# Last context's softmax sums over a DMA round trip, and expert rows gathered by adding

**Profiler page.** The page is one execution under the profiler, slowest core; times in us unless marked ns, Lnnn a source line. Parts: engine busy times, 40 slices in busy tenths (PEclk is TensorE's granted clock), DMA queues, the critical chain, the costliest instruction groups (busy, mean ns, idle before and its releaser), DMA issues.

```text
span 687.2 us, 14199 instructions
## 1 busy us (share of the span) xinstructions
PE 649.0 (94%) x4656; PEld 382.2 (56%) x4656; DVE 543.4 (79%) x962; ACT 445.6 (65%) x539; POOL 418.3 (61%) x489
## 2 busy tenths in 40 slices
PE   3788999998999999999999999999999999898995
PEld 2645555555555655555545654565456444555995
DVE  5976979895979798988888898979897969473445
ACT  2406777776586867676767667676767676575454
POOL 7479554888358754776478636863586975443003
PEclk9959999999999999999999999999999999998899
DMA  9336071343527251816090718161815120012012
GB/s 243 56 105 71 12 72 48 97 70 34 59 58 106 57 60 43 121 44 73 28 137 27 91 27 129 35 91 27 120 45 137 29 46 28 0 41 58 2 42 59
DMA packets 81978, 45.18 MB, mean 66 GB/s; under 512 B 65058, under 2 KB 75362, under 8 KB 81946
## 3 DMA queue, kind: packets, MB, share of 16 engines
q1 hardware_dynamic: 80936, 43.85, 37.3%
q0 software_dynamic: 448, 0.80, 0.4%
q10 hardware_dynamic: 562, 0.10, 0.1%
HBM read 28.73 MB, written 2.52 MB: 45 GB/s over the span
## 4 chain that ended last, share of the span: by engine, by line
PE 69%; DVE 7%; POOL 7%; issue 6%; DMA 5%; ACT 3%; POOLq 0%; SPq 0%; DVEq 0%; ACTq 0%
PE S L1448 25%; PE A L1468 24%; PE X L1507 10%; DVE PP L1105 2%; DMA zTh<-z_hi 2%; DMA raw<-ctx_dram 1%; DVE mx L1171 1%; PE X L1517 1%; DVE st L965 1%; PE A L1392 1%; DMA early<-xs_scratch 1%; POOL xs_scratch L703 1%; POOL z_lo L533 1%; PE X L1533 1%; PE X L1534 1%
## 5 line engine op out<-in xcount | busy, mean ns | idle before, releaser
L812 ACT ACTIVATE S<-S,mb 125x896 f32<-125x896 f32 x192 | 187.6, 977 | 161.2 <-PE S L1448 159.0
L1105 DVE TENSOR_TENSOR PP<-S,PP 125x896 f16<-125x896 f32 x192 | 208.3, 1085 | 55.8 <-ACT PP L817 55.8
L1171 DVE TENSOR_REDUCE mx<-X 128x1 f32<-128x500 f32 x336 | 215.6, 671 | 26.6 <-PE X L1507 20.6
L1468 PE MATMUL A<-PP,z_hi 125*128 125x448 f16 x768 | 208.8, 353 | 0.1
L817 ACT ACTIVATE PP<-S 125x896 f16<-125x896 f32 x192 | 175.7, 915 | 5.6
L1507 PE MATMUL X<-zTh,qh 128*128 128x500 f16 x336 | 130.3, 393 | 12.3 <-DVE mx L1171 7.9
L1468 PE MATMUL A<-PP,z_lo 125*128 125x448 f16 x384 | 124.0, 354 | 0.0
L1468 PEld LDWEIGHTS A<-PP,z_hi 125*128 125x128 f16 x768 | 75.2, 98 | 70.8 <-issue 0.9
L1448 PE MATMUL S<-qh,zTh 128*128 128x448 f16 x384 | 104.9, 355 | 2.5 <-DVE PP L1105 2.5
L1448 PE MATMUL S<-qh,zTl 128*128 128x448 f16 x384 | 104.4, 354 | 0.0
L1448 PE MATMUL S<-ql,zTh 128*128 128x448 f16 x384 | 104.4, 353 | 0.0
(11 more groups left out here) (259 smaller groups left out, 939.4 us busy)
## 6 DMA issues: line engine op xcount, KB each, us to landing
raw<-ctx_dram SPq DMA_DIRECT2D x14, 750.0 KB
Rb<-r_scratch SPq DMA_DIRECT2D x15, 448.0 KB, 3.6
wst<-in_w_dram SPq DMA_DIRECT2D x16, 256.0 KB
w<-in_w_dram SPq DMA_DIRECT2D x8, 256.0 KB
raw<-ctx_dram SPq DMA_DIRECT2D x2, 672.0 KB
early<-in_Wkv_dram SPq DMA_DIRECT2D x2, 512.0 KB, 9.8
xs_scratch<-Wo_s SPq DMA_DIRECT2D x1, 784.0 KB, 5.8
ys_scratch<-raw SPq DMA_DIRECT2D x3, 224.0 KB, 2.5
```

Of the source, the lines that this page charges most:

```text
L812: act.activation(s, s, ACT.Exp, bias=mb[:, p, c:c + 1]).then_inc(e_done, 1)
L1105: dve.tensor_tensor(Pl[:, k, :].rearrange("p (a r) -> p a r", a=2), S[0:CK, 2 * (c % 2):2 * (c % 2) + 2, 0:HR], Ph[:, k, :].rearrange("p ( ...
L1171: dve.reduce_max(mx4[:, np_].rearrange("q k t -> q (k t)")[:, j:j + 1], X[:, j % 2, 0:KB], AX).then_inc(mx_red, 1)
L1468: ins = mm(A[:, a, 0:HR], z[:, p, c, :], q[:, k, a * HR:(a + 1) * HR], start=(c == 0 and n < 2), stop=(c == NC - 1 and n >= 4))
```

**Timings so far.**

| what | before |
|---|---|
| median of three runs | 689.22 us |
| the profiled execution's own time, its span | 688.98 us, 687.2 us |
| PE, DVE, ACT, POOL busy | 94%, 79%, 65%, 61% of the span |
| the last context's values end (A copied from) | 628.75 us |
| first unit matmul on TensorE | 630.36 us |
| `totals` on TensorE; `shares` on TensorE | 631.56 to 637.62; 638.72 to 641.56 us |
| projection of the last context on TensorE | 648.35 to 651.03 us |
| last eviction of the units starts; last ys store lands, first gather | 668.82; 671.44 us |
| seven gathers issued, every 1.24 us | 671.44 to 679.93 us |
| last output DMA issued, end | 683.36, 687.2 us |

**Reference program.**

```python
# x (16,56,128), ctx (16,1500,128); 16 heads of 64, 8 experts with F = 512
xa = cross_attention(LN(x), ctx)      # scores over 1500 keys and one null key, softmax, values, Wo, LN
x  = x + tanh(g_xattn) * xa
t  = LN(x)                            # 896 tokens
e  = argmax(t @ wr + br)              # one expert of 8 for each token
y  = gelu(t @ w1[e] + b1[e]) @ w2[e] + b2[e]
out = x + tanh(g_ffn) * y
```

**Modification.** The last context takes the same round trip as the others: row to S7, sum on GpSimd, reciprocal on VectorE, DRAM, Rb, `normalise` on GpSimd. `totals`, `shares`, `divide`, `an_hi`, `an_lo` are gone. The projection moves from after unit 3 to after unit 6, the token tile's transpose from after unit 7 to after unit 11. The transposed load of the tokens is split in two halves; units 0 to 6 need the first only. TensorE's loading of the 14 expert numbers moves into chunk 9 of context 15 (`choose`). In the steps that route the first seven tiles, token transposes move from chunk 10 to 11 of context 14, the router from chunk 11 to chunk 0 of context 15, the choice on VectorE from chunk 0 to 1. The evictions of the units multiply by the gate, and the gathers add into x_s in the DMA, so VectorE's `finish` over seven tiles is gone; four tiles of output are sent after four gathers, the other three after the last.

```diff
@@ -332,7 +324,7 @@
-        U_Y, U_TOK = 3, 7
+        U_Y, U_TOK = 6, 11
         def flags(b):
...
@@ -470,17 +461,30 @@
             b = B
             sp.wait_ge(xs_out, 16 * ND)
-            sp.dma_start_transpose(xsT, xs_dram[:, :]).then_inc(xs_in, 16)
+            for h in range(2):
+                rows_ = slice(h * NS // 2, (h + 1) * NS // 2)
+                sp.dma_start_transpose(xsT[:, :, rows_], xs_dram[rows_, :]).then_inc(xs_in[h], 16)
+            sp.wait_ge(a_copied, b)
+            sp.wait_ge(a2_copied, b)
+            sp.wait_ge(tot_done, b - 1)
+            sp.dma_start(S7[:, :], Af[0:1, :].rearrange("o (r t) -> o r t", t=RT)).then_inc(s7_in, 16)
+            sp.wait_ge(r_done, b)
+            sp.dma_start(r_dram[0, :].rearrange("(r t) -> r t", t=RT), R7[:, :]).then_inc(r_out, 16)
+            sp.wait_ge(r_out, 16 * b)
+            sp.wait_ge(an_done, b - 1)
+            sp.dma_start(Rb[:, :], r_dram[0:1, :].partition_broadcast(128)).then_inc(rb_in, 16)
             ys_v = ys_dram.rearrange("(j p) d -> p j d", p=TT)
             for g in range(4):
                 js = slice(4 * g, min(4 * g + 4, NU))
                 sp.wait_ge(ev_done, g + 1)
                 sp.dma_start(ys_v[:, js, :], ysl[:, js, :]).then_inc(ys_out, 16)
+            sp.wait_ge(yg_in[0], 16 * GT)
+            sp.dma_start(out_v[:, 0:GT, :], x_s[:, 0:GT, :]).then_inc(out_done, 16)
             sp.wait_ge(fin_done, 1)
-            sp.dma_start(out_v[:, 0:ND, :], xn[:, 0:ND, :]).then_inc(out_done, 16)
-            sp.wait_ge(fin_done, 2)
             sp.dma_start(out_v[:, ND:NT, :], xn[:, ND:NT, :]).then_inc(out_done, 16)
-            sp.wait_ge(out_done, 32)
+            sp.wait_ge(yg_in[1], 16 * (ND - GT))
+            sp.dma_start(out_v[:, GT:ND, :], x_s[:, GT:ND, :]).then_inc(out_done, 16)
+            sp.wait_ge(out_done, 48)
         @block.gpsimd
...
@@ -644,11 +645,10 @@
                     if f["b_ge2"] and p == 1:
                         wait_ge(y_ready, b - 1)
                     normalise(1 - p)
-                if f["prep"] and f["main"] and f["znext"]:
+                if f["prep"] and f["main"]:
                     null_exponent(b + 1, 1 - p)
                 if f["tokens"]:
                     tokens()
-                    root(0)
                     root(1)
                 if f["znext"]:
                     if f["main"]:
...
@@ -693,6 +688,7 @@
                 pool.wait_ge(xt_in, 2)
                 pool.wait_ge(xs_clear, 16)
                 ch.link(pool.tensor_scalar(xhl[:, ts, 0, :], v, 1.0, 0.0, ALU.mult, ALU.add))
+                root(0)
                 pool.tensor_tensor(xhl[:, ts, 1, :], v, xhl[:, ts, 0, :], ALU.subtract).then_inc(tok_split, 1)
             def scatter():
...
@@ -749,13 +745,18 @@
             ch.base, ch.n = 0, n0 + (B - 6) // 2 * PER2
             for b in range(B - 4, B):
                 body(b, b % 2, flags(b))
+            b = B
+            total(b - 1, 1)
+            wait_ge(rb_in, 16 * b)
+            normalise(1)
             root(2)
             root(3)
             pool.wait_ge(ys_out, 16 * 4)
             for t in range(ND):
                 pool.indirect_dma_start(
-                    out=yg[:, t, :], out_offset=None, in_=ys_dram[:, :],
-                    in_offset=bass.IndirectOffsetOnAxis(ap=slot_i[:, t:t + 1], axis=0)).then_inc(yg_in, 16)
+                    out=x_s[:, t, :], out_offset=None, in_=ys_dram[:, :],
+                    in_offset=bass.IndirectOffsetOnAxis(ap=slot_i[:, t:t + 1], axis=0),
+                    compute_op=ALU.add).then_inc(yg_in[t // GT], 16)
         @block.scalar
...
@@ -877,14 +878,11 @@
                         act.activation(gate_w[:, :], gates[:, 1:2], ACT.Copy, scale=1.0 / W_SCALE).then_inc(gate_done, 1)
                     if c == 10 and not f["main"]:
                         queries(b + 2, p, 0)
-                    if c == 2 and f["main"] and f["prep"]:
+                    if c == 2 and f["main"]:
                         null_weight(b, p)
-                    if f["tokens"] and c == 10:
+                    if f["tokens"] and c == 11:
                         xt_copy(2, X[:, 1], 0, GT, 1.0, 0.0)
                         xt_copy(3, X[:, 0], GT, ND, 1.0, 0.0)
-                    if f["dispatch"] and c == 3:
-                        act.wait_ge(nrow_done, 1)
-                        act.activation(nullrow[:, :], nullrow[:, :], ACT.Exp, bias=shift0[0:1, 0:1]).then_inc(prow_done, 1)
             def shifts(nb, np_):
...
@@ -936,17 +934,8 @@
                     act.wait_ge(ye_ready, u - 3)
                 act.activation(gh[:, u % 4, 0:FC * TT], s, ACT.Copy).then_inc(gh_done, 1)
-            def an_hi(a):
-
-                hs = slice(a * H // 2, (a + 1) * H // 2)
-                act.wait_ge(div_done, a + 1)
-                act.activation(Anh[:, hs, 1, :], An[:, hs, :], ACT.Copy).then_inc(anh_done, 1)
-
             for u in range(NU):
                 hidden(u)
-                if u == 2:
-                    an_hi(0)
-                    an_hi(1)
                 if u == U_TOK + 2:
                     act.wait_ge(xt_ready, 5)
                     act.activation(xTh[:, ND * TT:NTOK], X[:, 1, 0:TT], ACT.Copy).then_inc(x7_done, 1)
...
@@ -1194,7 +1183,7 @@
                         take_y(b, 0)
                         dve.wait_ge(y_done, b)
                         moments(0, y_s[:, TL, :], 1e-6)
-                    if f["dispatch"] and c == 0:
+                    if f["dispatch"] and c == 1:
                         route(0, ND, oneh[:, 0:ND, :])
                     if f["dispatch"] and c == 2:
                         slots()
...
@@ -1277,8 +1266,9 @@
                 n = min(4, NU - 4 * g)
                 bank = Y_BANKS[g]
                 dve.wait_ge(ye_ready, 4 * g + n)
-                dve.tensor_copy(ysl[:, 4 * g:4 * g + n, :].rearrange("p j d -> p (j d)"),
-                                bank[:, 0:n * D]).then_inc(ev_done, 1)
+                dve.wait_ge(gate_done, 1)
+                dve.tensor_scalar(ysl[:, 4 * g:4 * g + n, :].rearrange("p j d -> p (j d)"), bank[:, 0:n * D],
+                                  gate_w[:, 0:1], None, ALU.mult).then_inc(ev_done, 1)
             def combine(e):
...
@@ -1297,32 +1287,10 @@
                 dve.scalar_tensor_tensor(xn[:, t0:t1, :], v, gate_w[:, 0:1], x_s[:, t0:t1, :], ALU.mult,
                                          ALU.add).then_inc(fin_done, 1)
-            def divide(a):
-
-                dve.wait_ge(rb_ready, a + 1)
-                hs = slice(a * H // 2, (a + 1) * H // 2)
-                af, r = (v[:, a * HR:(a + 1) * HR].rearrange("d (h n) -> d h n", n=NQ) for v in (Af, X_flat))
-                dve.tensor_tensor(An[:, hs, :], af, r, ALU.mult).then_inc(div_done, 1)
-
-            def an_lo(a):
-
-                hs = slice(a * H // 2, (a + 1) * H // 2)
-                dve.wait_ge(anh_done, a + 1)
-                ins = dve.tensor_tensor(Anl[:, hs, 1, :], An[:, hs, :], Anh[:, hs, 1, :], ALU.subtract)
-                ch.link(ins) if a == 0 else ins.then_inc(an_done, 1)
-
             for u in range(NU):
                 low(u)
-                if u == 0:
-                    dve.wait_ge(a_copied, B)
-                    dve.wait_ge(tot_ready, 1)
-                    dve.reciprocal(R7[:, :], X[:, 1, 400:400 + RT]).then_inc(r_done, 1)
                 if u == 1:
-                    divide(0)
-                    divide(1)
-                if u == 2:
-                    an_lo(0)
-                    an_lo(1)
+                    reciprocals(B - 1)
                 if u == U_Y + 2:
                     take_y(B, 1)
                     dve.wait_ge(y_done, B)
...
@@ -1545,12 +1510,14 @@
                             aux(b, p, c, part, f)
                         if f["main"] and part < 2:
                             pv(b, c, p, f["tail"], part)
-                    if f["tokens"] and c == 10:
+                    if f["tokens"] and c == 11:
                         pe.wait_ge(y_done, B - 2)
                         transpose_tokens(1, 0, GT, X[:, 1])
                         transpose_tokens(2, GT, ND, X[:, 0])
-                    if f["tokens"] and c == 11:
+                    if f["dispatch"] and c == 0:
                         route(4, 0, ND)
+                    if f["dispatch"] and c == 9:
+                        choose()
                     if f["dispatch"] and c == 1:
                         ranks()
                     if f["tokens"] and c == 8:
...
@@ -1581,27 +1548,14 @@
                              oneh[:, t:t + 1, :].broadcast_to([TT, ND - t, E]), start=False, stop=(t == ND - 1))
                 ins.then_inc(rank_ready, 1)
-            def totals():
-
-                pe.wait_ge(prow_done, 1)
-                pe.wait_ge(a_copied, B)
-                pe.wait_ge(a2_copied, B)
-                pe.wait_ge(slot_ready, 1)
-                for t in range(RT):
-                    o, cs = X[:, 1, 400 + t:401 + t], slice(t * 128, (t + 1) * 128)
```

(51 more changed lines are left out.)

**Outcome.** Change in run time: -1.4%.

The changed kernel takes 678.53 us (median of 4, 677.94 to 679.96) against 688.09 us for the kernel before (median of 4): ratio 0.9861, 95% interval 0.9828 to 0.9894, so 9.6 us faster. The profiled execution took 678.16 us, its span is 676.0 us.

The account below looks back on a forecast made before the run. TensorE was taken to set the pace after the last context, with the gathers ending about 1 us after it. The terms 9.1 - 1.5 + 0.5 + 1 = 9.1 us gave 680.1 us, range 676.5 to 684.0 us.

Parts of the forecast that it names:

- Sums and broadcast off TensorE: Stretch after the last context: removing `totals` (6.06 us), `shares` (2.84 us) and some 0.2 us from TensorE's path gains 9.1 us.
- the sequencer's lead: Units after `shares`: without that wait the sequencer has no lead, so 1.5 us of the gain is taken back.
- The round trip fits narrowly: Last context: the new round trip is done near 645 us, TensorE asks for it near 646 us, so it lies off the path.
- Context 14's stall of 2.11 us: Context 14's token transposes lose a 2.11 us stall, but about as much is given back, so no net gain.
- the ranks wait 1 us: Token steps: the ranks wait about 1 us for the later choice, part of what is given back against the stall.
- the expert numbers open a bubble of 1 us: Chunk 9: loading the expert numbers opens a bubble of about 1 us, part of what is given back.
- TensorE waits 1.65 us for the tokens: After the last context: TensorE waits 1.65 us for the tokens, then works almost without a gap until the experts end.
- the first half lands earlier: Token load ahead of the units: the first half lands earlier than the whole, worth 0.5 us.
- The end gains 1 us: End: the 1.15 us `finish` and its 0.84 us wait go, adding gathers may land later; 1 us gained.
- the rival: End: seven adding gathers take 3.5 us each, not 1.24, adding 16 us, about 696 us; chance of slower 0.03.

**Why the time came out near the prediction.**

The sum was 9.1 us and the measured gain 9.6 us. Its largest term was right for the stretch it was priced in, but two of its steps missed in opposite directions, by 3.4 and 3.0 us, and nearly cancelled: that the total came so near is luck.

- **Sums and broadcast off TensorE, 9.1 us less 1.5 us of the sequencer's lead: right in kind, and the main cause.** Doing this alone to the old kernel took it from 687.39 to 681.12 us (ratio 0.9893, interval 0.9847 to 0.9939), and the stretch from the last attention values to the last unit's eviction from 40.07 to 32.36 us, 7.7 us where 7.6 were forecast. With the sums put back on TensorE, the changed kernel took 680.76 us against 678.53, and 36.98 against 31.40 us in that stretch. What the prediction took as fixed is not: the 14 sum steps ran at 0.43 us each in the old trace, all at the lower of TensorE's two clocks (PEclk 0.50, 1.2 GHz). In the three other traced kernels with these sums the first of them ran at the full clock, at 0.22 us: eleven with the token load in halves and the early expert numbers alone, eight with the later token steps alone, seven where the sums were put back into the changed kernel. An idle TensorE ahead of the first unit doesn't tell these apart: the old kernel and the one with eight both have it, 1.65 us. So the sums' price hangs on the clock, and the parts need not add: what cheaper sums gain is gone once there are no sums. Alone, the round trip's 7.4, the later token steps' 3.8 and the 4.1 us of the token load in halves with the early expert numbers come to 15.3 us; less the 1.7 us that the adding gathers cost in the trace they would come to 13.6, and the change brings 9.6. These 4 us are not clear of noise, as each of the four has an interval of 1.7 to 3.2 us to either side. The traces, one execution each, say the same of the units: 7.7, 1.4 and 3.5 us less alone, 8.7 us less together.

  Each sum step loads 128 columns of float32 weights twice, in two overlapping loads of 187 ns each at the full clock, where a 16-bit load of 128x128 takes 97 ns. The Trainium skill, "TensorE: Matmul & The Clock Gate", section "Weight-path perf modes — Fast Weight Load (FWL) and DoubleRow", says that its fast weight load is on for 128 weights of a type other than float32; the trace agrees in direction.

- **The round trip fits narrowly, done near 645 us and asked for near 646: right, with more room.** It was done at 639.36 us and asked for at 641.39 us, 15.1 and 17.1 us behind the copy of the last values, where the forecast had 16 and 17. The load of the row of sums took 2.3 us and not 3.4. The forecast's own terms come to 14.6 us, which from 629 us gives 643.6 and not 645.

- **Context 14's stall of 2.11 us, TensorE's wait for VectorE among the transposes of the tokens, is worth nothing, because the ranks wait 1 us and the expert numbers open a bubble of 1 us: wrong.** Neither came. With the later token steps alone the old kernel took 683.33 us against 687.39 (ratio 0.9944, interval 0.9919 to 0.9969), and contexts 14 and 15 took 66.44 us against 69.77. The ranks don't wait: the choice ended 2.1 us ahead of their first matmul in the old kernel (604.89 and 606.94 us), and in the changed one 0.2 us ahead (602.28 and 602.46 us), and in both that matmul starts 0.38 us after the one before it; so the later choice only used up the slack. With the token load in halves and the early expert numbers alone context 15 took 27.66 us against 27.46, so there is no bubble of 1 us. And the stall cost more than its 2.11 us: the granted clock behind it was 0.62 over 4.49 us, with a pair of score matmuls every 0.75 us in place of 0.38. In the three profiled kernels that keep the stall context 14 takes 41.2 to 42.9 us; in the five without it 37.6 to 38.3 us at a clock of 1.00. This step failed by 3.4 us.

- **TensorE waits 1.65 us for the tokens, and the first half lands earlier, 0.5 us: near in size, but the wait was read wrongly.** In the old trace the tokens land 0.45 us behind the last values; the other 1.20 us of the gap is no wait that the profile shows. With the whole load and the late expert numbers put back the changed kernel took 678.36 us against 678.53, and its units 0.95 us more; there the tokens land 0.1 us behind the values and the gap is still 1.74 us. What fills it, most likely the loading of the expert numbers, no run shows by itself. Counted from the copy of the last values, TensorE starts the first unit 1.9 us sooner in the changed kernel (0.2 us ahead of it, not 1.7 us behind), and then waits 0.94 us for ScalarE and VectorE to finish it.

- **The end gains 1 us: wrong in sign.** The end, from the last eviction of the units on, grew from 18.38 to 20.34 us. With plain gathers and VectorE's sum put back into the changed kernel the end took 18.60 us and the kernel 676.65 us, against 678.53. An adding gather holds GpSimd 1.49 us and not 0.93, so seven start 1.79 us apart and not 1.24, 3.85 us later at the end; each lands 3.3 us after its issue and not 2.5. What is saved is the sum of 1.15 us and part of the last output's landing. The path that ends last runs through these gathers: the eighth tile's output is issued at 668.87 us, the last three tiles' at 673.41 us. The Trainium skill, "DMA: Bandwidth & Descriptors", section "SWDGE vs HWDGE vs iDMA", says that adding in a DMA is possible only from GpSimd's software queue; the trace agrees as far as it goes: all seven are on that queue, as the plain ones were, and no run here tries another. The sum priced the adding gather by the plain one's 1.24 us and gave only its landing a doubt; a slower gather stood only in the rival, at 3.5 us each and 16 us in all, where 1.79 us each was measured.

Open: how much of the sums' price is the clock's in the typical execution. Only one execution of each kernel is traced, and the clock of the units in those with the sums on TensorE was 0.87, 0.91, 0.91 and 0.91, not always with an idle stretch ahead (with the sums put back into the changed kernel there is neither the gap nor context 14's stall, and it is 0.91 as well). So the round trip's share of the full change is 2 to 3 us by the times, with overlapping intervals, and 5.6 us of units by the one trace, of which 1 us goes again at the end; the experiments don't settle which.

**What to carry to other kernels.**

Price a step on TensorE at the clock that the stretch around it is granted, and look at what a stall does to the matmuls behind it: here 2.11 us of waiting cost 3.4 us of the two contexts. Parts of a change that share such a stretch need not add; undo each in the full change as well as doing it alone. Before a gap is put down to a transfer, compare its landing with the end of the gap: here the tokens had landed 1.20 us before TensorE began. A DMA that adds saves an engine's sum, but where a row of gathers is the path to the end, its slower issue can cost more than the sum: measure one gather of each kind first.

**What the runs showed of the hardware.**

- An adding gather of 112 rows of 512 bytes makes 128 packets where the plain one makes 32: the seven make 896 and 224 for the same 0.40 MB. GpSimd holds each 1.49 us in place of 0.93.
- TensorE's clock fell with hardly an idle moment ahead: with the token load in halves alone it came to the sums after a single wait of 0.21 us, ran the first eleven steps at 0.22 us and the last three at 0.43 us, all the time busy by the profile.
- Units whose weights are addressed by a register take 2.0 us each, by the distance of their first matmuls (628.03, 630.05, 632.01 us). In the old kernel, right behind the 14 float32 matmuls of the broadcast (2.84 us), the first took 1.3 us (642.15 to 643.47 us), the next 1.8 us (to 645.25 us) and the one after 2.0 us (to 647.28 us). That the sequencer had run ahead there is a reading, not shown.
